# Spreading the normalisation roots over channels by fp32 products on 32-row tiles

## The chip, the cores and the metric

One Trainium2 chip, one core. The metric is the device time in microseconds of one execution. Before the change three runs took 287.61, 288.06 and 288.07 us (median 288.06).

## The reference, cut to what matters

Input x is (8, 64, 24, 24) in fp32: 8 images, 64 channels, 576 pixels. Five times the network normalises each pixel over its 64 channels:

```python
def _ln_c(v, eps=1e-06):          # over channels; _ln_t is the same over tokens, eps=1e-05
    m = jnp.mean(v, axis=1, keepdims=True)
    s = jnp.var(v, axis=1, keepdims=True)
    return (v - m) / jnp.sqrt(s + eps)

x = x + _L0_conv_ref(_ln_c(x), ...)   # LN 0, then gram products of 32 channels, a 1x1 convolution
t = _to_tokens(x)
t = t + _L0_ffn_ref(_ln_t(t), ...)    # LN 1, routed mixture of experts, and LN 2 on its output
x = _from_tokens(t, x)
x = x + _L1_conv_ref(_ln_c(x), ...)   # LN 3, 3x3 convolution
t = _to_tokens(x)
t = t + _L1_ffn_ref(_ln_t(t), ...)    # LN 4, mixture of 8 experts, top 2
```

What the change touches is the factor 1 / sqrt(s + eps): one number for each pixel, by which all 64 channels of the pixel are multiplied.

## The kernel before, in words

Data lie as 128 partitions (two images of 64 channels) by 2304 columns (4 pairs of images, 576 pixels each). The columns are cut into six chunks of 384 (`BANK`), and each chunk's statistics into three pieces of 128 columns (`STATS`, `STAT`). For LN i and chunk c the steps are:

- `center` (PE, L511): a product with a 128 x 128 matrix takes the mean away and leaves the chunk in a PSUM bank; ScalarE writes its square to Q and a copy to D.
- `root` (PE, L545): small products with `piece_mean` give the variances of a batch of one to three chunks (`BATCHES`, L132). Chunk j of a batch has the 32 rows from 32 j on: statistic k of image half h is row 2k + h there, and once more 16 rows further on. The 128 columns are the pixels of a piece.
- the root itself: ScalarE takes the square root (L860) and VectorE the reciprocal (L1052) in most batches; two batches (LN 2's first and LN 4's second) use a series of nine VectorE operations (L1057 to L1067). The result is the tile `roots`.
- `high_and_low` (VectorE, L1070 to L1073): two operations that split a root into a part rounded to fp32r and the rest. The first 16 rows of each 32 hold the one, the last 16 the other, in the tile `rows` of type fp32r. The second operation releases `inverted`, for which TensorE waits.
- `spread` (PE, L549 to L569): for one chunk three products, one for each piece. The stationary operand is `stat_sel` (96 rows by 128 columns, ones in the rows of that chunk and piece, both halves of its 32 rows, so that the two parts are added in PSUM), the moving one is `rows` (96 by 128, fp32r). The result is the root of each pixel in all 64 channels.
- `spread` (DVE, L1075 to L1106): VectorE multiplies that with the copy D, chunk by chunk, and releases `normed`.

`stat_sel` is built at the start by GpSimd: a memset (L969) and three copies (L976), for which the first spread waits. VectorE clears `rows` (L1019).

The order of the work is written out by hand: `ORDER` (L183) holds one list for PE, one for ACT and one for DVE, and `order` (L224) turns it into calls. Nothing is planned at run time; every engine works its list strictly in turn and waits on semaphores. In PE's list the spreads stand one chunk at a time, 30 in all, in 17 places: next to centrings, to `warm` and `unread` (products whose results nobody uses, L529 and L519, put where TensorE would stand idle), between steps of the first mixture (`hidden0` L695, `down0` L713), between convolutions (L740), and between steps of the second mixture (`hidden` L785, `down` L808; "mix n" in the list is the next n of these). The banks that a batch's chunks lie in differ (`LN_BANK`, `ln_bank`), except that the third chunk of some batches takes the bank of the first and waits for its multiplication.

Who waits for the spreads: VectorE's multiplication; after LN 0 `amplify` (L580) and the gram products; after LN 1 the router; after LN 2 the centring of LN 3 (L511); after LN 3 the convolution (L740); after LN 4 the logits (L754) and `hidden` (L785).

Of the kernel before, what the change touches and what calls it, by code (L numbers as in the profile page):

```python
# [173 lines left out]
def second_mixture():  # L174
# [3 lines left out]
    for n in range(0, STEPS, 2):  # L178
# [6 lines left out]
        unread 9, center 0 0, center 0 1, root 0 0, center 0 2, center 0 3, spread 0 0, root 0 1, amplify 0, center 0 4, center 0 5, spread 0 1, spread 0 2,  # L185
        l1 0, root 0 2, amplify 1, turned 0, spread 0 3, spread 0 4, spread 0 5, turned 1, turned 2, l1 1, products 0 0, products 0 1, amplify 2, turned 3,
# [3 lines left out]
        root 1 0, products 5 2, products 5 3, spread_l1 4, spread 1 0, spread_l1 5, spread 1 1, spread 1 2, fc 4, fc 5, center 1 3, center 1 4, center 1 5,  # L190
        root 1 1, root 1 2, warm 2, spread 1 3, spread 1 4, unread 3, spread 1 5, warm 2, route_logits, warm 2, route_loads, warm 2, route_picks, warm 4,
        hidden0 0, weights, unread 5, hidden0 2, bias, down0 0 0, hidden0 4, down0 0 1, hidden0 6, down0 1 0, hidden0 8, down0 1 1, hidden0 10, root 2 0, down0 2 0, hidden0 12, down0 2 1, spread 2 0, spread 2 1, hidden0 14, spread 2 2,
        center 3 0, center 3 1, center 3 2, down0 3 0, down0 3 1, root 3 0, unread 3, root 2 1, spread 3 0, spread 3 1, spread 3 2, conv 0,
        spread 2 3, spread 2 4, conv 1, center 4 0, spread 2 5, center 3 3, center 4 1, center 4 2, center 3 4, root 4 0, center 3 5, unread 3, root 3 1,
        spread 4 0, spread 4 1, warm 2 1, spread 4 2, mix 1, logits 0 0, logits 0 1, mix 1, logits 0 2, mix 7, turn_all 0, spread 3 3, spread 3 4,
        spread 3 5, mix 1, conv 2, mix 2, conv 3, mix 4, center 4 3, center 4 4, mix 2, center 4 5, mix 4, root 4 1, mix 6, spread 4 3, spread 4 4,
# [43 lines left out]
def build(nc, x, early_in, mix0_in, late_in, gates_hbm, out):  # L240
# [4 lines left out]
    with ctx:  # L245
# [3 lines left out]
        def sem(name):  # L249
            return ctx.enter_context(nc.semaphore(name))  # L250
# [23 lines left out]
        high = sb("high", [32 * GCH, STAT], F32R)  # L274
        rows = sb("rows", [32 * GCH, 6 + GROUPS, STAT], F32R)
        stat_sel = sb("stat_sel", [32 * GCH, GCH, STATS, 128], F32R)
# [74 lines left out]
        rows_zero, sel_zero, sel_done = sem("rows_zero"), sem("sel_zero"), sem("sel_done")  # L351
# [121 lines left out]
        def _(pe):  # L473
# [75 lines left out]
            def spread(i, c):  # L549

                b = batch_of(i, c)
                cs = BATCHES[i][b]
                if (i, c) == (0, 0):
                    pe.wait_ge(rows_zero, 1)
                    pe.wait_ge(sel_done, GCH)
                pe.wait_ge(LN[i]["inverted"], b + 1)
                if i != 2:
                    pe.wait_ge(LN[i]["copied"], cs[-1] + 1)
                if (i, c) == (2, GCH):
                    pe.wait_ge(LN[3]["normed"], GCH)  # L560
                if i == 3 and c >= GCH:
                    pe.wait_ge(gT_done, 3)
                k = same_bank(i, c)
                if k in cs:
                    pe.wait_ge(LN[i]["normed"], k + 1)
# [401 lines left out]
        def _(pool):  # L967
            pool.dma_start(X[0:64, PIX:2 * PIX], xv[1, 0]).then_inc(second_x, 16)
            pool.memset(stat_sel[:, :, :, :].bitcast(F32), 0.0).then_inc(sel_zero, 1)  # L969
            pool.memset(img[:, :, :].rearrange("p b n -> p (b n)"), 0.0).then_inc(img0, 1)  # L970
            pool.wait_ge(sel_zero, 1)
            pool.wait_ge(img0, 1)
            pool.wait_ge(rows_ld, 16)
            for j in range(GCH):
                one = slice(32 * j, 32 * j + 32)
                pool.tensor_copy(stat_sel[one, j], E("stat_rows")[one].rearrange("p (k m) -> p k m", k=STATS)).then_inc(sel_done, 1)  # L976
            pool.wait_ge(sel_done, GCH)
# [37 lines left out]
        def _(ve):  # L1015
# [3 lines left out]
            ve.memset(rows[:, :, :].bitcast(F32), 0.0).then_inc(rows_zero, 1)  # L1019
            ve.wait_ge(rows_zero, 1)  # L1020
# [25 lines left out]
            def root_(i, b):  # L1046
# [20 lines left out]
                then(ve.scalar_tensor_tensor(out=y, in0=work[:, :], scalar=5.0, in1=y, op0=ALU.add, op1=ALU.mult), root)  # L1067
                high_and_low(i, b, n, y)
# [388 lines left out]
```

## Time and profile before

| what | us |
|---|---|
| median of three runs | 288.06 |
| span of the profiled execution, first to last instruction | 284.1 |
| that span against the median of the runs | 3.96 less |
| TensorE busy (products) | 269.6 |
| VectorE busy | 157.7 |
| ScalarE busy | 144.0 |
| GpSimd busy | 34.0 |

The profile gives the profiled execution by its span; a time of its own with what lies around it is not listed. In a timeline row the columns are: start, length, engine, line, operation, what is written from what, shape (rows by columns of the stationary operand, then rows by columns of the moving one), and how many instructions run into one another in the row; in brackets idle time ahead of it and what ended it. Times are us from the span's start. A matmul's record includes the time until its last result is written, 0.2 to 0.3 us, so that consecutive records overlap, and start differences tell how long the array is held. The granted clock of TensorE is 1.000 as a mean over the span.

### The profile page before, as it was taken

How to read it: one execution, taken by the hardware profiler on the slowest of the kernel's cores; microseconds unless marked ns; L12 is line 12 of the kernel's file. 1: busy time of each engine (PE TensorE's matmuls, PEld its weight loads, DVE VectorE, ACT ScalarE, POOL GpSimd, SP SyncE). 2: the span in 40 equal slices, each digit the busy share in tenths (PEclk: the TensorE clock that was granted, in tenths of full speed). 3: DMA queues.
4: the chain of work that ended last, by engine and by line, in shares of the span. 5: the costliest groups of instructions: out<-in, count | busy, mean ns of one | idle time of the engine just before them, and what ended most of it. 6: DMA issues, size and time to landing. Idle time of an engine off the chain costs nothing.

```text
span 284.1 us, 6438 instructions
## 1 busy us (share of the span) xinstructions
PE 269.6 (95%) x2456; PEld 138.9 (49%) x2456; DVE 157.7 (56%) x363; ACT 144.0 (51%) x231; POOL 34.0 (12%) x75
## 2 busy tenths in 40 slices
PE   8899899999899898999989999999999999999993
PEld 6464333345664456657356434533444444444672
DVE  5576987886753375546735148473344444443444
ACT  3643343535368565056612445265555656666671
POOL 6224546300026100000000000000000000000000
PEclk9999999999999999999999999999999999999999
DMA  7726868670000000000029980000876900800010
GB/s 192 287 50 179 224 201 231 198 268 0 0 2 1 2 1 2 2 0 2 0 41 203 208 156 0 2 0 14 178 157 134 201 0 3 163 24 0 2 40 21
DMA packets 11566, 24.09 MB, mean 85 GB/s; under 512 B 2192, under 2 KB 4400, under 8 KB 11408
## 3 DMA queue, kind: packets, MB, share of 16 engines
q1 hardware_dynamic: 9808, 19.19, 27.5%
q0 software_dynamic: 1328, 3.84, 5.4%
q10 hardware_dynamic: 400, 0.66, 0.8%
q8 instruction: 20, 0.33, 0.5%
q14 instruction: 10, 0.08, 0.1%
HBM read 14.73 MB, written 1.33 MB: 57 GB/s over the span
## 4 chain that ended last, share of the span: by engine, by line
PE 82%; DVE 9%; issue 3%; ACT 3%; DVEq 1%; ACTq 0%
PE PS L785 22%; PE PS L808 22%; PE PS L740 6%; PE PS L615 5%; PE PS L511 5%; PE PS L567 3%; PE PS L545 3%; PE PS L713 2%; PE PS L695 2%; PE PS L519 2%; PE PS L604 2%; DVE h L1141 2%; PE PS L754 2%; PE PS L580 1%; DVE roots L1052 1%
## 5 line engine op out<-in xcount | busy, mean ns | idle before, releaser
L785 PE MATMUL PS<-N,late 64*64 64x512 f32 (+1 forms) x640 | 70.6, 550 | 0.0
L951 ACT ACTIVATE amp<-PS,late 128x1024 f32<-128x1024 f32 (+1 forms) x40 | 39.1, 1025 | 34.4 <-PE PS L785 34.4
L951 ACT ACTIVATE h<-PS,late 128x1024 f32<-128x1024 f32 (+1 forms) x40 | 39.1, 1025 | 29.4 <-PE PS L785 29.4
L785 PEld LDWEIGHTS PS<-N,late 64*64 64x64 f32 x640 | 26.1, 132 | 33.1 <-issue 32.1
L808 PE MATMUL PS<-amp,late 64*64 64x512 f32 (+1 forms) x320 | 35.3, 548 | 0.0
L808 PE MATMUL PS<-h,late 64*64 64x512 f32 (+1 forms) x320 | 35.0, 548 | 0.0
L1316 DVE SCALAR_TENSOR_TENSOR D<-PS,late,moved 128x512 f32<-128x512 f32 (+1 forms) x24 | 14.8, 657 | 28.5 <-PE PS L808 22.9
L1316 DVE SCALAR_TENSOR_TENSOR D<-PS,late,gB_odd 128x512 f32<-128x512 f32 x16 | 11.3, 747 | 28.9 <-PE PS L808 28.9
L1322 DVE TENSOR_TENSOR X<-D,X 128x512 f32<-128x512 f32 (+1 forms) x40 | 25.3, 633 | 2.1
L411 POOL DMA_DIRECT2D moved<-amp x40 | 19.7, 497 | 22.3 <-DMA moved<-amp 12.9
L849 ACT ACTIVATE Q<-PS 128x384 f32<-128x384 f32 x24 | 11.6, 489 | 20.9 <-PE PS L511 20.8
L808 PEld LDWEIGHTS PS<-h,late 64*64 64x64 f32 x320 | 13.8, 133 | 16.3 <-issue 15.6
L1141 DVE TENSOR_TENSOR h<-moved,amp 128x384 f32<-128x384 f32 x40 | 19.8, 546 | 3.2 <-PE PS L615 2.9
L808 PEld LDWEIGHTS PS<-amp,late 64*64 64x64 f32 x320 | 13.5, 133 | 15.7 <-issue 14.3
L615 PE MATMUL PS<-h,early 128*64 128x384 f32 x96 | 19.8, 507 | 1.2 <-DVE h L1141 1.0
L511 PE MATMUL PS<-X,early 128*128 128x384 f32 x48 | 19.7, 533 | 0.3 <-DVE N L1080 0.3
L740 PE MATMUL PS<-img,late 64*64 64x288 f32 x288 | 18.4, 404 | 0.6 <-issue 0.6
L567 PE MATMUL PS<-rows,stat_sel 96*128 96x128 f32 x90 | 14.3, 288 | 2.2 <-DVE yraw L1300 0.9
L567 PEld LDWEIGHTS PS<-rows,stat_sel 96*128 96x128 f32 x90 | 11.7, 190 | 8.1 <-issue 5.6
L740 PEld LDWEIGHTS PS<-img,late 64*64 64x64 f32 x288 | 11.8, 132 | 6.8 <-issue 2.0
L934 ACT ACTIVATE amp<-PS,w2b1sel 128x576 f32<-128x576 f32 x16 | 11.0, 734 | 5.0 <-PE PS L695 4.8
L874 ACT ACTIVATE amp<-PS,bnw 128x384 f32<-128x384 f32 x12 | 7.4, 665 | 11.9 <-PE PS L580 11.9
(154 smaller groups left out, 295.0 us busy)
## 6 DMA issues: line engine op xcount, KB each, us to landing
gB_odd<-gates_hbm SPq DMA_DIRECT2D x4, 1024.0 KB, 13.8
moved<-amp SPq DMA_DIRECT2D x40, 96.0 KB, 3.3
moved<-amp POOLq DMA_DIRECT2D x35, 96.0 KB, 3.0
moved<-gates_hbm SPq DMA_DIRECT2D x4, 512.0 KB, 7.4
moved<-gates_hbm SPq DMA_DIRECT2D x2, 1024.0 KB, 9.8
late<-late_in SPq DMA_DIRECT2D x1, 1852.0 KB, 7.6
moved<-gates_hbm SPq DMA_DIRECT2D x4, 256.0 KB, 5.6
mix<-mix_in SPq DMA_DIRECT2D x1, 897.0 KB, 8.9
```

The source lines that it names most:

```text
L411: queue.dma_start(moved[MID * s:MID * s + rows, n % SLOTS, :, :], amp[64 * (s // 2) + d:64 * (s // 2) + d + rows, c, :, :]).then_inc(lande ...
L511: pe.matmul(psum(ln_bank(i, c)), E("center"), X[:, chunk(c)], start=True, stop=True).then_inc(LN[i]["centered"], 1)
L567: mm = pe.matmul(PS[:, ln_bank(i, c), k * STAT:(k + 1) * STAT], stat_sel[:, cs.index(c), k], rows[:, ROWS_AT[i] + b, :], start=True, stop= ...
L615: mm = pe.matmul(PS[64 * half:64 * half + 64, Y_BANK[c % 2], 0:BANK], w, gram[:, 2 * (t % 2) + half, :], start=t == 0, stop=t == GT - 1, s ...
L740: mm = pe.matmul(PS[o:o + 64, 2 * CONV_PAIR[p] + j, 0:HALFPIX], w[q, tap, :], iv[q, j * ROWS + dy:j * ROWS + dy + ROWS, dx:dx + WD], start ...
L785: mm = pe.matmul(PS[64 * r:64 * r + 64, 2 * ring(n) + half, 0:w], L("w1")[rows, u:u + 64], N[rows, a:a + w], start=True, stop=True, skip_g ...
L808: mm = pe.matmul(PS[64 * half:64 * half + 64, down_bank(m) + r, 0:w], L("w2")[rows, u:u + CH], hid(n, half)[rows, 0:w], start=b == 0, stop ...
L849: act.activation(cols(Q, c), psum(ln_bank(i, c)), ACT.Square).then_inc(LN[i]["squared"], 1)
L951: act.activation(h2[n // 2 % 2][:, 2 * (n % 2):2 * (n % 2) + 2, 0:w], pair(ring(n), w), ACT.Gelu, bias=L("b1")[:, BLOCKS * g + b:BLOCKS * ...
L1141: ve.tensor_tensor(gram[:, 2 * (t % 2) + half, :], src, amp[:, c, half, :], ALU.mult).then_inc(gram_done, 1)
L1316: ve.scalar_tensor_tensor(out=tmp[r][:, 0:w], in0=PS[:, down_bank(m) + r, 0:w], scalar=L("b2")[:, e:e + 1], in1=gB[q % 2][:, e, 0:w], op0= ...
L1322: ve.tensor_tensor(X[:, a:a + w], tmp[r][:, 0:w], X[:, a:a + w], ALU.add).then_inc(o_add, 1)
```

## The change

The roots go to TensorE as fp32 values straight from `roots`; there is no rounding and no split. A spread's product contracts only the 32 rows of its own chunk, rows 32 j to 32 j + 31 of both operands, so it runs on a 32-row tile of the array. All chunks of one call are computed in one loop, statistic by statistic, chunk after chunk within a statistic, so that products on different row tiles and into different banks follow each other directly. The stationary operand is read straight from the loaded constants (`stat_rows`), of which only the first 16 rows of each 32 now hold ones. `stat_sel`, `rows` and `high` go, with their memsets and copies.

```diff
-        spread 0 0, root 0 1, amplify 0, center 0 4, center 0 5, spread 0 1, spread 0 2,
-        l1 0, root 0 2, amplify 1, turned 0, spread 0 3, spread 0 4, spread 0 5, turned 1, ...
+        spread 0 0, root 0 1, amplify 0, center 0 4, center 0 5, spread 0 1 2,
+        l1 0, root 0 2, amplify 1, turned 0, spread 0 3 4 5, turned 1, ...
...
-        spread_l1 4, spread 1 0, spread_l1 5, spread 1 1, spread 1 2, fc 4, ...
+        spread_l1 4, spread 1 0 1, spread_l1 5, spread 1 2, fc 4, ...
...
-            def spread(i, c):
+            def spread(i, *cs):
-                b = batch_of(i, c)
-                cs = BATCHES[i][b]
-                if (i, c) == (0, 0):
-                    pe.wait_ge(rows_zero, 1)
-                    pe.wait_ge(sel_done, GCH)
+                b = batch_of(i, cs[0])
+                group = BATCHES[i][b]
+                pe.wait_ge(rows_ld, 16)
                 pe.wait_ge(LN[i]["inverted"], b + 1)
...
+                for c in cs:
+                    if same_bank(i, c) in group:
+                        pe.wait_ge(LN[i]["normed"], same_bank(i, c) + 1)
+                ones = E("stat_rows").rearrange("p (k m) -> p k m", k=STATS)
                 for k in range(STATS):
-                    mm = pe.matmul(PS[:, ln_bank(i, c), k * STAT:(k + 1) * STAT], stat_sel[:, cs.index(c), k],
-                                   rows[:, ROWS_AT[i] + b, :], start=True, stop=True, skip_group_check=True)
-                mm.then_inc(LN[i]["spread"], 1)
+                    for c in cs:
+                        at = slice(32 * group.index(c), 32 * group.index(c) + 32)
+                        mm = pe.matmul(PS[:, ln_bank(i, c), k * STAT:(k + 1) * STAT], ones[at, k], roots[at, ROWS_AT[i] + b, :],
+                                       start=True, stop=True, skip_group_check=True)
+                        if k == STATS - 1:
+                            mm.then_inc(LN[i]["spread"], 1)
...
-            pool.memset(stat_sel[:, :, :, :].bitcast(F32), 0.0).then_inc(sel_zero, 1)
...
-            for j in range(GCH):
-                one = slice(32 * j, 32 * j + 32)
-                pool.tensor_copy(stat_sel[one, j], E("stat_rows")[one]...).then_inc(sel_done, 1)
...
-            ve.memset(rows[:, :, :].bitcast(F32), 0.0).then_inc(rows_zero, 1)
-            ve.wait_ge(rows_zero, 1)
...
-                    then(ve.reciprocal(y, y), root)
-                    high_and_low(i, b, n, y)
+                    ve.reciprocal(y, y).then_inc(LN[i]["inverted"], 1)
...
-            def high_and_low(i, b, n, y):
-
-                then(ve.tensor_scalar(high[0:n], y, E("stat_low")[0:n], None, ALU.mult), root)
-                ve.tensor_tensor(rows[0:n, ROWS_AT[i] + b, :], y, high[0:n].bitcast(F32), ALU.subtract).then_inc(LN[i]["inverted"], 1)
```

PE's calls are now these 18, with the number of chunks in each: LN 0: 1, 2, 3; LN 1: 2, 1, 2, 1; LN 2: 2, 1, 2, 1; LN 3: 3, 2, 1; LN 4: 2, 1, 2, 1. The rest of PE's list, and the lists of ACT and DVE, are as they were.

## Rows read from the trace of the kernel before

**Rows 1.** The page: busy time of the engines, and the chain by engine.
```profile
PE 269.6 (95%) x2456; PEld 138.9 (49%) x2456; DVE 157.7 (56%) x363; ACT 144.0 (51%) x231; POOL 34.0 (12%) x75
...
PE 82%; DVE 9%; issue 3%; ACT 3%; DVEq 1%; ACTq 0%
```

**Rows 2.** Groups of TensorE by line and form: busy us, mean ns, idle before.
```profile
L511 PE MATMUL PS<-X,early 128*128 128x384 f32 x48 | 19.7, 533 | 0.3 <-DVE N L1080 0.3
...
L567 PE MATMUL PS<-rows,stat_sel 96*128 96x128 f32 x90 | 14.3, 288 | 2.2 <-DVE yraw L1300 0.9 <-DVE rows L1073 0.8 <-DVE img L1101 0.4
```

**Rows 3.** Timeline of TensorE: two 64-row tiles, full array, 8 rows, 16 columns.
```profile
12.04 0.92 PE L580 MATMUL PS<-N,early 64*128 64x384 f32 x4
12.88 1.56 PE L511 MATMUL PS<-X,early 128*128 128x384 f32 x4
...
79.15 0.39 PE L658 MATMUL PS<-pickd,mix 8*128 8x16 f32 x2 [0.33 <-DVE pickd L1193]
...
132.94 1.51 PE L754 MATMUL PS<-late,N 128*128 128x16 f32 x12
```

**Rows 4.** Timeline of VectorE, first batches of LN 0.
```profile
8.96 0.94 DVE L1052 RECIPROCAL roots<-roots 32x128 f32<-32x128 f32 x1 [2.04 <-ACT roots L860]
...
10.24 0.28 DVE L1073 TENSOR_TENSOR rows<-roots,high 32x128 fp32r<-32x128 f32 x1
11.33 0.56 DVE L1106 TENSOR_TENSOR N<-PS,D 128x384 f32<-128x384 f32 x1 [0.81 <-PE PS L567]
...
14.76 1.02 DVE L1106 TENSOR_TENSOR N<-PS,D 128x384 f32<-128x384 f32 x2 [0.67 <-PE PS L567]
```

**Rows 5.** Timeline of TensorE, amplify 1.
```profile
16.23 0.92 PE L580 MATMUL PS<-N,early 64*128 64x384 f32 x4
```

**Rows 6.** Timeline of VectorE and TensorE, LN 1, first batch.
```profile
63.72 0.54 DVE L1092 SCALAR_TENSOR_TENSOR N<-PS,D 128x384 f32<-128x384 f32 x1
...
64.78 0.86 PE L639 MATMUL PS<-N,early 128*128 128x384 f32 x2
```

**Rows 7.** Timeline of TensorE and VectorE, end of LN 1.
```profile
73.25 0.88 PE L519 MATMUL PS<-fill 128*128 128x128 f32 x6
...
74.92 0.54 DVE L1092 SCALAR_TENSOR_TENSOR N<-PS,D 128x384 f32<-128x384 f32 x1
```

**Rows 8.** Timeline of TensorE and VectorE, LN 2's first pair.
```profile
100.91 0.88 PE L567 MATMUL PS<-rows,stat_sel 96*128 96x128 f32 x6
...
101.50 0.62 DVE L1080 SCALAR_TENSOR_TENSOR N<-PS,mix,D 128x384 f32<-128x384 f32 x1 [0.64 <-PE PS L567]
...
101.72 1.24 PE L695 MATMUL PS<-N,w1sel 64*128 64x288 f32 x8
```

**Rows 9.** Timeline of VectorE, LN 3's first batch.
```profile
111.72 1.55 DVE L1101 TENSOR_TENSOR img<-PS,D 128x384 f32<-128x384 f32 x4 [0.64 <-PE PS L567]
```

**Rows 10.** Timeline of TensorE, a single spread between centrings.
```profile
123.23 0.74 PE L567 MATMUL PS<-rows,stat_sel 96*128 96x128 f32 x3
123.81 1.18 PE L511 MATMUL PS<-X,early 128*128 128x384 f32 x3
```

**Rows 11.** Timeline of TensorE, LN 4's first batch and the mixture's first step.
```profile
129.91 0.89 PE L567 MATMUL PS<-rows,stat_sel 96*128 96x128 f32 x6
130.63 1.08 PE L529 MATMUL PS<-early,fill 128*128 128x256 f32 x4
...
131.92 1.09 PE L785 MATMUL PS<-N,late 64*64 64x512 f32 x8
```

**Rows 12.** Timeline of TensorE, LN 3's last chunk.
```profile
145.44 0.52 PE L567 MATMUL PS<-rows,stat_sel 96*128 96x128 f32 x3 [0.41 <-DVE img L1101]
145.89 1.09 PE L808 MATMUL PS<-amp,late 64*64 64x512 f32 x8
```

**Rows 13.** Timeline of TensorE, LN 4's last chunk.
```profile
179.22 0.55 PE L567 MATMUL PS<-rows,stat_sel 96*128 96x128 f32 x3
179.70 0.66 PE L808 MATMUL PS<-amp,late 64*64 64x512 f32 x4
```

More of the change, by code:

```diff
@@ L184 @@
     "PE": """
-        unread 9, center 0 0, center 0 1, root 0 0, center 0 2, center 0 3, spread 0 0, root 0 1, amplify 0, center 0 4, center 0 5, spread 0 1, spread 0 2,
-        l1 0, root 0 2, amplify 1, turned 0, spread 0 3, spread 0 4, spread 0 5, turned 1, turned 2, l1 1, products 0 0, products 0 1, amplify 2, turned 3,
+        unread 9, center 0 0, center 0 1, root 0 0, center 0 2, center 0 3, spread 0 0, root 0 1, amplify 0, center 0 4, center 0 5, spread 0 1 2,
+        l1 0, root 0 2, amplify 1, turned 0, spread 0 3 4 5, turned 1, turned 2, l1 1, products 0 0, products 0 1, amplify 2, turned 3,
         l1 2, products 0 2, products 0 3, spread_l1 0, spread_l1 1, products 1 0, amplify 3, products 1 1, products 1 2, products 1 3, products 2 0, l1 3,
@@ L193 @@
[L193 to L196, printed above, removed]
+        root 1 0, products 5 2, products 5 3, spread_l1 4, spread 1 0 1, spread_l1 5, spread 1 2, fc 4, fc 5, center 1 3, center 1 4, center 1 5,
@@ new lines @@
+        root 1 1, root 1 2, warm 2, spread 1 3 4, unread 3, spread 1 5, warm 2, route_logits, warm 2, route_loads, warm 2, route_picks, warm 4,
+        hidden0 0, weights, unread 5, hidden0 2, bias, down0 0 0, hidden0 4, down0 0 1, hidden0 6, down0 1 0, hidden0 8, down0 1 1, hidden0 10, root 2 0, down0 2 0, hidden0 12, down0 2 1, spread 2 0 1, hidden0 14, spread 2 2,
+        center 3 0, center 3 1, center 3 2, down0 3 0, down0 3 1, root 3 0, unread 3, root 2 1, spread 3 0 1 2, conv 0,
+        spread 2 3 4, conv 1, center 4 0, spread 2 5, center 3 3, center 4 1, center 4 2, center 3 4, root 4 0, center 3 5, unread 3, root 3 1,
@@ L197 @@
+        spread 4 0 1, warm 2 1, spread 4 2, mix 1, logits 0 0, logits 0 1, mix 1, logits 0 2, mix 7, turn_all 0, spread 3 3 4,
+        spread 3 5, mix 1, conv 2, mix 2, conv 3, mix 4, center 4 3, center 4 4, mix 2, center 4 5, mix 4, root 4 1, mix 6, spread 4 3 4,
         mix 4, spread 4 5, mix 2, logits 1 0, logits 1 1, logits 1 2, mix 8, turn_all 1, mix 118,
@@ L1066, in root_ @@
                                              op0=ALU.add, op1=ALU.mult), root)
-                then(ve.scalar_tensor_tensor(out=y, in0=work[:, :], scalar=5.0, in1=y, op0=ALU.add, op1=ALU.mult), root)
-                high_and_low(i, b, n, y)
-            def high_and_low(i, b, n, y):
-                then(ve.tensor_scalar(high[0:n], y, E("stat_low")[0:n], None, ALU.mult), root)
-                ve.tensor_tensor(rows[0:n, ROWS_AT[i] + b, :], y, high[0:n].bitcast(F32), ALU.subtract).then_inc(LN[i]["inverted"], 1)
+                ve.scalar_tensor_tensor(out=y, in0=work[:, :], scalar=5.0, in1=y, op0=ALU.add, op1=ALU.mult).then_inc(LN[i]["inverted"], 1)
             def spread(i, c):
@@ L1379, in packed @@
     piece_mean = np.zeros((2, 64, STATS, 2, 16), np.float32)
[L1380 removed]
+    stat_rows = np.zeros((4, 32, STATS, 2, 64), np.float32)
     for k in range(STATS):
@@ L1383, in packed @@
             piece_mean[half, :, k, :, 2 * k + half] = 1 / CH
-            stat_rows[:, :, 2 * k + half, k, half, :] = 1
+            stat_rows[:, 2 * k + half, k, half, :] = 1
     l1_sum = np.zeros((128, PIECES, 32), np.float32)
```

22 lines of the change are left out of this document (3 added, 19 removed).

## The prediction

> **What bounds the kernel now.** I read three views, in this order. The engine table and the chain of waits first: TensorE is busy 269.6 of 284.1 us, and 82% of the chain that ended last is its work, 9% VectorE's [rows 1]. So a pass added to TensorE's queue is paid in full unless it falls into one of the queue's waits. Then the groups by form: the centring has 24 products on record as 48 instructions, so an fp32 product is two passes here, while the spread's 90 products (30 chunks by 3 statistics) are 90 instructions, one pass each, since they are fp32r [rows 2]. Then the timeline around each of the 17 places where spreads stand now, because what a place costs hangs on what stands before and behind it and on who waits for the first chunk.
>
> **Prices.** A pass that loads 128 columns: twelve passes over only 16 columns take 1.51 us [rows 3] and six over 128 columns 0.88 [rows 7], so six more add 0.63; three more spread passes add 0.33 (0.88 against 0.55) [rows 8, 13]. I take 0.112; the load of 128 columns sets it, not the columns streamed. A product with 8 rows, which needs a 32-row tile, runs its two passes in 0.39 with its tail [rows 3], like a full-array one, so fewer rows save nothing.
> Side by side: four passes of 384 columns on two 64-row tiles take 0.92, four on the full array 1.56 [rows 3], so two are hidden and a pass is 0.32. From 12.04 to 12.88 the array is held 0.84, which is 0.64 and 0.20. This 0.20 is what a change of tile shape costs in fp32: 0.09 to drain, 0.10 for a first load that nothing hides. The one-pass spread pays 0.14 (0.48 for three passes, 0.81 for six, between tiled neighbours) [rows 8, 13], and next to full-array work almost nothing.
> The Trainium skill (TensorEngine Tiling (Array Packing), Key Properties) says that changing the tiling mode drains the engine; the rows agree, with 0.09. By that rule alone, without the exposed load, each new change would be priced at 0.09, and the 17 added changes would cost about 1.7 us less.
>
> **The new block.** Every call, of one, two or three chunks, is 6 rounds of 0.112 and a change of 0.20: 0.87. Against today: a pair between tiled neighbours 0.81, a single one 0.48, a triple 1.15. Where a neighbour is full-array work, the block adds a change that isn't there now, 0.20 in front and 0.15 behind (the work behind a one-pass spread waits 0.05 more for its first load today: 0.86 for two passes at 64.78 [rows 6]). So a single block costs TensorE 0.39 to 0.72, a pair 0.06 to 0.35, a triple saves 0.28 or costs nothing. The calls are 8 single, 8 double, 2 triple. And the first chunk of a block is now complete after 0.66 and a tail of 0.28, where three passes took 0.34 and the same tail: VectorE, which takes the chunks in turn, starts 0.3 to 0.4 later.
>
> **What it gives back.** After each of 12 roots two VectorE operations go, with the releases between them: the reciprocal ends at 9.90, the rows at 10.52, so 0.62 [rows 4]. It counts only where the array is free by then.
>
> **Place by place, in us on the end:**
> LN 0. First chunk: roots ready at 9.90 instead of 10.52. TensorE is free at 9.94 (the centring before it), starts at 10.01, ends its block so that VectorE multiplies at 10.99, not 11.33: 0.34 earlier [rows 4]. At 14.15 the array is then busy until 13.94, not waiting for rows; the pair changes shape first and its results come at 14.97, where VectorE started at 14.76 [rows 4]: 0.25 late. Its next work, the maximum for l1, is what amplify 1 waits for, with about 0.2 of release steps: 16.43 instead of 16.23 [rows 5]. The triple adds 0.04 (0.34 saved, two changes in). Sum +0.24.
> LN 1. The pair at 62.7 is no longer late for its roots, and VectorE starts chunk 0 at 63.70, against 63.72 [rows 6]; so the single one behind, which waits for that bank, starts at 64.40 as now, and holds the array 0.87 instead of 0.36 up to fc 4 at 64.78, plus fc 4's first load [rows 6]: +0.54. At 72.5 the pair, six unread passes at 73.25 and a single one now share a shape; after it there are three changes: 72.60, 73.47, 74.34, results at 75.28. VectorE was ready for the last chunk at 74.92 [rows 7], and the router chain follows it: +0.39. (The 0.98 that VectorE saves on two roots is not used.)
> LN 2. At 100.91 [rows 8] the array was free at 100.61, so 0.21 is won, but the pair's results come at 101.64 and VectorE's six operations from 101.50 on [rows 8] set the centring: +0.17.
> LN 3. The triple behind root 2 1 can't start before 111.11 whatever the roots do; results at 112.05, so VectorE starts at 112.09 instead of 111.72 [rows 9], and the convolution waits for its second chunk: +0.37.
> Between convolutions, +0.06 for a pair. At 123.23 a single block between centrings [rows 10]: two changes and 0.34 of passes, +0.72.
> LN 4. From 129.91 to 131.92 stand a pair, four warm passes and a single one [rows 11]: 2.01 today; 0.87, 1.06 (0.86 [rows 11] and a change) and 0.87 then: +0.78.
> LN 3, second half. At 144.17 a pair waits for VectorE's copy of the gates, as now; its first result is 0.41 later, the single one waits for the product of that result and starts at 145.85 instead of 145.44, and holds the array 0.86 instead of 0.45 [rows 12]: +0.83.
> In the second mixture: a pair +0.06, a single one 0.87 for 0.48 [rows 13]: +0.39.
> Sum: 0.24 + 0.54 + 0.39 + 0.17 + 0.37 + 0.06 + 0.72 + 0.78 + 0.83 + 0.06 + 0.39 = 4.55.
>
> **At nothing.** The memsets and copies of the selector tile on GpSimd (1.1 and 1.5 us) and of the row tile on VectorE (0.9): they lie beside the first loads and the first centring; GpSimd's next duty that anyone waits for, half_sel, waits for its own load. The new wait for the ones is long met; it can cost TensorE's sequencer one more step of 0.1 where a block is released late, three places, which I leave to the range. The matrix of ones is no larger.
>
> The span becomes 288.6. The profile gives no run time of its own beside its span; the median of the runs stands 3.96 over the span, and I keep that: **292.6 us**, 1.6% slower. 0.2%, or 0.58 us, is about what a measurement of this kernel can tell from no change.
>
> **Rivals.** *Absorbed* (0.10): the delays of VectorE's first chunk or the changes don't add up, because a wait behind them (moves by DMA in the first stage, gates in the last) had room. For it: the terms at 14.15, 100.91, 111.13 and 144.17 are waits, 0.20 + 0.17 + 0.37 + 0.41; against it: each is followed by work that today starts right at its release. With them and half the changes gone, +2: 290.1.
> *Faster* (0.05): the place is the release of the block by the roots. VectorE's rows end about 0.05 ahead of the first pass at seven places (14.15, 18.40, 62.86, 72.53, 74.01, 100.91, 111.13). If the array is really idle there and a change into 32-row tiles is free, 0.62 comes back at seven places, 4.3, against 8 x 0.34 - 2 x 0.34 = 2.0 of passes: -2.3, 285.8. It decides at 0.29 per place. Against it: five of the seven stand right behind work that ends within 0.1 of it.
> *One tile after another* (0.07): nothing here runs three row tiles with 128 columns each. If they queue, 8 pairs add 6 passes and 2 triples 12: 72 x 0.112 = 8.1, 300.7.
> *Loads not hidden inside a tile* (0.03): five of six loads per block come out, 18 x 5 x 0.10 = 9.0, 301.6. Against it: the same row group's loads are hidden in every full-array series, 0.112 a pass. The Trainium skill (TensorE: Matmul & The Clock Gate, Part 3, The mechanism) says that a load runs under a matmul only where the row groups differ; this rival is that rule.
> *It isn't felt* (0.03), within 0.58.
>
> **How the numbers follow.** The forecast as described has 0.72 and by itself spans 291.2 to 294.2 (a third off either way for changes and release steps). The range takes in Absorbed and the case of triples alone queueing (2 x 12 x 0.112 = 2.7, 295.3): 289.5 to 295.6. Slower 0.92, same 0.03, faster 0.05.
>
> **What would show it.** 180 spread passes in place of 90, in 6 rounds about 0.11 apart with 2 or 3 starts within 0.01; 0.09 to 0.10 between the columns' end of the work before and the first pass; VectorE's first multiplication at 10.99, and at 112.1 plus what has come before. Span at the start of the mixture (131.92 today) at 135.2; the last steps unchanged. Wrong would be: rounds of 0.22 or 0.34, gaps of one pass in front of a block, or a time at 131.92 that is equal or earlier.

## The result, and the profile after

The changed kernel takes 292.98 us (median of 291.99, 292.13, 293.82 and 295.94) against 288.03 of the kernel before, measured beside it; the ratio taken over the executions (not that of the two medians, which is 1.0172) is 1.0196, with a 95% interval of 1.0139 to 1.0253. Measured once more it was 292.69 and 1.0202 [1.0152, 1.0252]. It is slower; whether by more or less than 2% the intervals leave open. 292.6 and the range 289.5 to 295.6 had been predicted. Every ratio in this document leaves out the executions that are more than 1.5% above the fastest of the same kernel (3 of 10 with one pass and the parts kept, 1 of 12 with one pass and one part on tiles, 1 of 6 with the singles on the full array, 3 of 70 of the kernel before), while medians and means hold them all.

The page of the changed kernel, and its groups by form for the spread; these answer to [rows 1, 2]:

```profile
span 290.2 us, 6581 instructions
PE 275.5 (95%) x2546; PEld 142.0 (49%) x2546; DVE 150.6 (52%) x338; ACT 144.0 (50%) x231; POOL 31.4 (11%) x71
...
PE 80%; DVE 5%; ACT 5%; DMA 4%; issue 3%; SPq 1%; POOL 0%; DVEq 0%; ACTq 0%
...
L564 PE MATMUL PS<-roots,early 32*128 32x128 f32 x180 | 16.7, 286 | 1.7 <-DVE yraw L1281 0.9 <-DVE img L1082 0.7 <-DVE N L1073 0.2
```

There are 180 spread passes for 90, TensorE is busy 5.9 us longer and the span is 6.1 longer; VectorE is busy 7.1 less, and its share of the chain was 9% and is now 5%; how little of that reaches the end is measured below (1.3 to 1.6 us). The profiled execution took 291.99 for a span of 290.2. In every run listed for any kernel here 1.8 to 1.9 us lie around the span, so the profiled execution of before (span 284.1) took about 285.9 and was a quick one, 2.1 below its median.

The timeline of TensorE at the places of [rows 4 to 13]:

```profile
10.16 0.90 PE L564 MATMUL PS<-roots,early 32*128 32x128 f32 x6
10.99 0.85 PE L541 MATMUL PS<-Q,early 128*32 128x128 f32 x12
...
14.14 0.94 PE L564 MATMUL PS<-roots,early 32*128 32x128 f32 x12
15.01 0.54 PE L587 MATMUL PS<-amp,early 128*32 128x96 f32 x16
...
16.44 0.92 PE L578 MATMUL PS<-N,early 64*128 64x384 f32 x4 [0.25 <-DVE rl L1096]
...
125.32 0.93 PE L564 MATMUL PS<-roots,early 32*128 32x128 f32 x6
126.18 2.85 PE L507 MATMUL PS<-X,early 128*128 128x384 f32 x8
...
135.11 1.09 PE L783 MATMUL PS<-N,late 64*64 64x512 f32 x8
...
149.01 0.90 PE L564 MATMUL PS<-roots,early 32*128 32x128 f32 x6 [0.71 <-DVE img L1082]
149.84 1.45 PE L806 MATMUL PS<-amp,late 64*64 64x512 f32 x8
151.05 5.95 PE L738 MATMUL PS<-img,late 64*64 64x288 f32 x72
156.81 1.90 PE L783 MATMUL PS<-N,late 64*64 64x512 f32 x16
```

A block, single, double or triple, holds the array 0.83 to 0.88, unless the work behind it waits for something else. The starts of the pair at 101.81 are 0, 0.007, 0.214, 0.220, 0.325, 0.332, 0.437, 0.444, 0.549, 0.555, 0.660 and 0.667: six rounds, 0.21 for the first and 0.11 for the others, as "What would show it" asks. The first block starts 0.61 earlier than before and `amplify` 1 still starts 0.21 later. Of this 0.21, 0.14 were there before any spread: the first sums product of LN 0 starts at 7.85 here and at 7.71 before.

VectorE's first multiplications behind LN 0's pair and LN 3's triple, against 14.76 and 111.72 in [rows 4, 9]:

```profile
15.11 1.02 DVE L1087 TENSOR_TENSOR N<-PS,D 128x384 f32<-128x384 f32 x2 [1.88 <-PE PS L564]
...
113.36 0.82 DVE L1082 TENSOR_TENSOR img<-PS,D 128x384 f32<-128x384 f32 x2 [1.65 <-PE PS L564]
```

Setting each start beside that of the same instruction before gives the time lost by place, and its cumulated prediction:

| start before | what | lost so far | predicted |
|---|---|---|---|
| 16.23 | `amplify` 1 | 0.21 | 0.20 |
| 72.53 | second part of LN 1 | 0.80 | 0.78 |
| 75.89 | router | 1.12 | 1.17 |
| 103.44 | centring of LN 3 | 1.28 | 1.34 |
| 112.91 | convolution 0 | 1.65 | 1.71 |
| 123.81 | centring behind the single block | 2.37 | 2.49 |
| 131.92 | second mixture | 3.19 | 3.27 |
| 145.89 | mixture step behind LN 3's last chunk | 3.95 | 4.10 |
| 146.80 | convolution 2 | 4.25 | 4.10 |
| 151.16 | mixture step behind convolution 2 | 5.65 | 4.10 |
| 179.70 | last step behind a spread | 6.08 | 4.55 |

Up to 149.84 the forecast holds within 0.15. Then 1.69 us come at a place where nothing was changed: one mixture step is 0.30 longer and convolution 2 is 1.40 longer than before. The table by stretches, in which the column behind the engines is the granted clock:

```profile
146.00:148.00 2.00, 1.14 (x26) 0.91 (x21) 0.55 (x1) 0.15 (x1) 0.00 (x0) 1.00 0.00 0
148.00:150.00 2.00, 1.29 (x16) 1.01 (x16) 1.14 (x4) 0.00 (x0) 0.00 (x0) 1.00 0.19 37
150.00:152.00 2.00, 2.00 (x16) 0.81 (x16) 0.51 (x1) 0.00 (x0) 0.00 (x0) 0.61 0.33 74
152.00:154.00 2.00, 2.00 (x24) 1.17 (x20) 0.00 (x0) 0.00 (x0) 0.00 (x0) 0.54 0.77 147
```

The clock fell from its level of 2.4 GHz to that of 1.2 GHz for most of 150 to 154 us, after a stretch in which TensorE was busy 2.43 of 4.00 us. The time lost is 2 x (1 - 0.61) + 2 x (1 - 0.54) = 1.70 us, which is the 1.69 found by place. The same stretch of the kernel before, 142 to 146, has 2.73 busy of 4.00 and no fall:

```profile
142.00:144.00 2.00, 1.31 (x26) 0.59 (x18) 0.53 (x1) 0.96 (x1) 0.00 (x0) 1.00 0.00 0
144.00:146.00 2.00, 1.42 (x13) 1.27 (x17) 1.11 (x5) 0.00 (x0) 0.00 (x0) 1.00 0.17 32
```

So of the span's 6.08, 1.69 is the clock, 0.14 the later start ahead of any spread, and the rest, 4.25, the change's own work (4.39 with that start).

### The profile page after: what moved, and what is told of

Its sections match the earlier page's. It is cut to its first block, busy times and chain, and to the rows that moved or that the text cites. A ratio compares the mean times of both kernels' runs of the same rounds, so it can differ in the third digit from the quotient of the medians.

```text
span 290.2 us, 6581 instructions
## 1 busy us (share of the span) xinstructions
PE 275.5 (95%) x2546; PEld 142.0 (49%) x2546; DVE 150.6 (52%) x338; ACT 144.0 (50%) x231; POOL 31.4 (11%) x71
## 3 DMA queue, kind: packets, MB, share of 16 engines
HBM read 14.73 MB, written 1.33 MB: 55 GB/s over the span
## 4 chain that ended last, share of the span: by engine, by line
PE 80%; DVE 5%; ACT 5%; DMA 4%; issue 3%; SPq 1%; POOL 0%; DVEq 0%; ACTq 0%
PE PS L783 22%; PE PS L806 22%; PE PS L738 7%; PE PS L564 5%; PE PS L507 4%; PE PS L613 3%; PE PS L711 3%; DMA moved<-amp 3%; PE PS L541 3%; PE PS L693 2%; DMA X<-x_in 2%; PE PS L752 1%; PE PS L602 1%; ACT amp L872 1%; ACT Q L847 1%
## 5 line engine op out<-in xcount | busy, mean ns | idle before, releaser
L738 PE MATMUL PS<-img,late 64*64 64x288 f32 x288 | 19.7, 426 | 1.2 <-issue 1.2
L564 PE MATMUL PS<-roots,early 32*128 32x128 f32 x180 | 16.7, 286 | 1.7 <-DVE yraw L1281 0.9
L564 PEld LDWEIGHTS PS<-roots,early 32*128 32x128 f32 x180 | 13.4, 186 | 8.6 <-issue 8.4
L738 PEld LDWEIGHTS PS<-img,late 64*64 64x64 f32 x288 | 12.5, 141 | 8.5 <-issue 4.1
```

The source lines that it names most:

```text
L738: mm = pe.matmul(PS[o:o + 64, 2 * CONV_PAIR[p] + j, 0:HALFPIX], w[q, tap, :], iv[q, j * ROWS + dy:j * ROWS + dy + ROWS, dx:dx + WD], start ...
```

## The experiments

Each was measured beside the kernel before, whose median was 287.19, 287.80, 287.95 and 287.42 us in the four groups of runs (13, 29, 17 and 11 runs). As a fall of the clock proved to come in some runs and not in others, the last column takes it out: the mean over a kernel's runs, each less (1 - its mean granted clock) x its span. That is an estimate, and it takes out too much where the clock is low behind TensorE's last work, as here in the profile of "one pass, one part, tiles":

```profile
284.30:286.30 2.00, 0.00 (x0) 0.00 (x0) 0.00 (x0) 0.00 (x0) 0.00 (x0) 0.57 0.26 66
```

Of the 6.0 us that the column takes from this run, 0.9 cost nothing. The standard error of the column is 0.1 for the kernel before, 0.2 to 0.35 for those with ten or twelve runs, and 0.3 to 0.6 for those with four or six.

| kernel | median | ratio to before, interval | mean clock | mean without falls |
|---|---|---|---|---|
| before (70 runs) | 287.5 | | 0.9975 | 286.8 |
| changed (10) | 292.7 | 1.0202 [1.0152, 1.0252] | 0.9922 | 290.9 |
| one chunk per call | 296.55 | 1.0370 [1.0293, 1.0448] | 0.9855 | 292.6 |
| fp32 on the full array | 294.42 | 1.0278 [1.0231, 1.0325] | 0.9982 | 294.0 |
| singles on the full array | 293.18 | 1.0151 [1.0081, 1.0221] | 0.9928 | 291.1 |
| one pass, parts kept, tiles | 286.57 | 0.9989 [0.9944, 1.0034] | 0.9931 | 285.7 |
| one pass, one part, tiles | 286.77 | 0.9967 [0.9940, 0.9995] | 0.9888 | 283.6 |
| one pass, one part, full array | 286.91 | 0.9987 [0.9956, 1.0017] | 0.9941 | 285.3 |
| changed, step moved (10) | 290.6 | 1.0132 [1.0102, 1.0162] | 0.9980 | 290.2 |
| before, step moved | 288.11 | 1.0030 [1.0000, 1.0061] | 0.9975 | 287.4 |
| tiles, parts kept, step moved | 286.97 | 0.9979 [0.9949, 1.0010] | 0.9958 | 285.6 |
| changed, idle time filled | 292.78 | 1.0187 [1.0127, 1.0248] | 0.9935 | 291.2 |

(Of the two kernels run twice the ratio is that of the second time.)

### Are the chunks side by side worth anything?

```diff
-        ..., spread 0 1 2, ... spread 0 3 4 5, ...
+        ..., spread 0 1, spread 0 2, ... spread 0 3, spread 0 4, spread 0 5, ...
```
and so for all 18 calls: each chunk's six passes are issued one after the other, on the same tiles.

> The changed kernel with one chunk per call again, in the order of before (30 calls), still fp32 on 32-row tiles. My theory (each pass on its own costs 0.112 us of the array, chunks of a batch run side by side in the changed kernel): 8 pairs get 6 passes more, 2 triples 12, 8.1 us, of which some 1.9 fall into waits for VectorE at 101 and 111 us; so 6.2 over the changed kernel (5.4 to 7.0), about 299. Rival (the changed kernel's passes are not really side by side, or the array is not what is short): under 2 us over it.

The timeline at LN 2's pair:

```profile
102.56 1.26 PE L564 MATMUL PS<-roots,early 32*128 32x128 f32 x12
103.75 1.24 PE L693 MATMUL PS<-N,w1sel 64*128 64x288 f32 x8
```

The pair holds the array 1.19 instead of 0.87; seven of the eight pairs cost these 0.32 on the end, and LN 0's triple 0.65; LN 3's triple at 113 and its pair at 152 stand in waits and cost nothing. The starts of the twelve passes show why: 102.56, .77, .89, .89, 103.00, .10, .11, .22, .22, .33, .44, .55. The second chunk's first passes start while the first chunk's last ones go on. Work on different row tiles overlaps even where it is issued one chunk after the other, though only by about half: 1.19, between the 0.87 side by side and the 1.54 that follow below for the full array. At the start of the mixture this kernel is 1.40 behind the changed one, and without falls its mean is 1.7 behind. The rest of its 3.9 in the medians is the clock: its profiled execution has a fall of twice the length (0.87, 0.50 and 0.78 in the three stretches of 4 us from 136 on), worth 3.4, at another place than the changed kernel's. The expected 6.2 is refuted, and with it the full price of the prediction's rival "one tile after another".

### Is it the tiles that cost, or the passes?

```diff
-                        mm = pe.matmul(..., ones[at, k], roots[at, ROWS_AT[i] + b, :], ...)
+                    mm = pe.matmul(..., stat_sel[:, cs.index(c), k], roots[:, ROWS_AT[i] + b, :], ...)
```
fp32 in two passes as in the changed kernel, one chunk per call, but on the full array with the zero-padded selector of before.

> Fp32 roots, two passes, one chunk per call, no high and low parts, but on the full array: the stationary operand is the selector tile of before in fp32 with zeros in the other chunks' rows. Against x_serial only the tile shape differs. Theory: 17 places lose changes of shape, 9 in front and 8 behind at 0.2 us each, 3.4, of which 3 show: 296.2 (295.4 to 297). Rival (changes of shape cost nothing on the end): equal to x_serial within 0.5.

```profile
103.01 1.60 PE L565 MATMUL PS<-roots,stat_sel 96*128 96x128 f32 x12
104.55 0.76 PE L693 MATMUL PS<-N,w1sel 64*128 64x288 f32 x4
...
127.71 0.83 PE L565 MATMUL PS<-roots,stat_sel 96*128 96x128 f32 x6
128.38 2.10 PE L509 MATMUL PS<-X,early 128*128 128x384 f32 x6
```

A pair holds the array 1.54 here, 0.35 more than on tiles one after the other: on the full array its passes start 0.112 apart, all but the first. A single chunk between full-array work holds it 0.67, six times 0.112, where it is 0.86 on a tile. Without the falls this kernel is 1.4 behind that with one chunk per call on tiles, not 3.0 ahead, and in the profiles it is 1.05 behind at the start of the mixture: I had taken the tiles for serial. The medians, 294.42 and 296.55, say the opposite of that, and only because one kernel's runs have falls (0.9855) and the other's don't (0.9982).

### One pass on the tiles

```diff
-                                       ones[at, k], roots[at, ROWS_AT[i] + b, :], ...
+                                       ones[at, k], rows[at, ROWS_AT[i] + b, :], ...
...
-                    ve.reciprocal(y, y).then_inc(LN[i]["inverted"], 1)
+                    then(ve.reciprocal(y, y), root)
+                    high_and_low(i, b, n, y)
```
The calls of the changed kernel, but the two fp32r parts of before: one pass for each product.

> High and low parts kept as before (fp32r, one pass, two VectorE operations per root), but on 32-row tiles with a batch's chunks side by side and the changed kernel's calls. Theory (what costs is the second pass, with the late first chunk that it brings): the passes of a pair fall from 6 to 3 rounds and of a triple from 9 to 3; by place -0.4 in LN 0, +0.15 at 64, -0.3 at 117, +0.3 at 123, 0 at 130, -0.3 at 175: 0.7 under the kernel before, 287.3 (286.5 to 288.5). Rival (the tile shape is what costs): 290 or more.

```profile
100.31 0.55 PE L568 MATMUL PS<-rows,ones_r 32*128 32x128 f32 x6 [0.23 <-DVE rows L1067]
100.79 0.51 PE L697 MATMUL PS<-N,w1sel 64*128 64x288 f32 x2
...
122.66 0.55 PE L568 MATMUL PS<-rows,ones_r 32*128 32x128 f32 x3
123.14 1.24 PE L511 MATMUL PS<-X,early 128*128 128x384 f32 x3
```

A block holds 0.48. Against before a pair gives back 0.14 to 0.34 where it shows (here 100.91 to 101.72 was 0.81) and LN 0's triple 0.41, while a single chunk next to a centring costs 0.29 or 0.30; where a pair and a single one stand close together, at 72 and 130, they cancel. The second mixture starts 0.62 earlier, of which 0.38 had been there at the first sums product, 7.33 for 7.71. Without falls the mean is 0.8 under that of the kernel before in its own group (285.7 for 286.5), as expected; with them it isn't distinguished from it. The tile shape and the order of the calls are not what made the change slow.

### The second pass alone

```diff
-                    then(ve.reciprocal(y, y), root)
-                    high_and_low(i, b, n, y)
+                    ve.reciprocal(rows[0:n, ROWS_AT[i] + b, :], y).then_inc(LN[i]["inverted"], 1)
```
in the kernel above: it is the changed kernel with one pass for two. The low part of each root is left out, so it is less exact.

> The changed kernel with everything but the second pass: 32-row tiles, chunks side by side, no two VectorE operations after a root, but the roots rounded once to fp32r and one pass for each product (the low part of each root is left out). It isolates what full fp32 costs: 3 rounds of 0.112 in each of 17 blocks and 0.06 of load that nothing hides, 6.7 us where all of it is on the path, less where a block waits for its roots or for VectorE anyway. Theory: the start of the second mixture (135.11 in the changed kernel) comes 5 to 6 us earlier, at 129 to 130, and the time is 285.0 (span 281.8 at a clock of 1.000; one fall of the clock, as the unsplit full-array version had behind 134 us, would add 1.7). Rival: the second pass hides in waits and the cost of the changed kernel is its tile shapes; then the start is not before 132.

```profile
100.18 0.55 PE L568 MATMUL PS<-rows,ones_r 32*128 32x128 f32 x6
100.68 1.24 PE L697 MATMUL PS<-N,w1sel 64*128 64x288 f32 x8
...
122.53 0.54 PE L568 MATMUL PS<-rows,ones_r 32*128 32x128 f32 x3
123.00 1.24 PE L511 MATMUL PS<-X,early 128*128 128x384 f32 x3
```

Against the changed kernel the work behind a block comes 0.37 to 0.39 earlier at nearly every place (at LN 0's three blocks, at 73, 75, 102, 113, 119, 125, 132, 134, 180 and 185 us), whether the block is single, double or triple: three rounds of 0.112 and 0.05. Only at 64.6 (0.18) and 103.9 (0.02) does most of it vanish; at the latter the work behind then waits for VectorE. The mixture started at 131.17, 3.95 earlier: the places up to there give 4.8, a little less than the 5 to 6 expected, an earlier start 0.62, and a fall of the clock at 63 to 67 us took back 1.5. Of the pair and the single chunk at 147 and 149 together only 0.42 shows. Summed over the whole kernel the places give 6.0 us, where 17 x 0.387 would be 6.6. The means without falls differ by 290.9 - 283.6 = 7.3, of which up to 0.9 can be what the column takes out too much here. The result itself gains only 1.2 us on the kernel before, as eleven of its twelve runs have a clock of 0.994 or less.

### What the two VectorE operations are worth

```diff
-                    then(ve.reciprocal(y, y), root)
-                    high_and_low(i, b, n, y)
+                    ve.reciprocal(rows[0:n, ROWS_AT[i] + b, :], y).then_inc(LN[i]["inverted"], 1)
```
in the kernel before.

> The kernel before, with its full-array fp32r spreads one chunk at a time, but the roots rounded once to fp32r: the low part of each root is left out, and with it VectorE's two operations after each root. It prices what the change gives back (0.62 us of VectorE after each of 12 roots). Theory, from the alignment of the changed kernel: it counts only where TensorE waits for roots: about 0.6 in LN 0's first batch, 0.1 to 0.3 at each of three or four further places; 1.4 us under the kernel before, span about 282.7, ratio 0.995. Rival: the roots are on the path at all seven places where rows end just ahead of a first pass, 4.3 us, ratio 0.985, and the change loses more in its passes than was worked out.

```profile
134.00:138.00 4.00, 4.00 (x22) 1.64 (x26) 2.95 (x11) 2.33 (x3) 0.00 (x0) 0.58 0.00 0
```

From 102 us to the fall everything is 1.58 earlier than before, 0.28 of it from an earlier first sums product; then the fall, from 134.6 to 138.1, takes 1.69, a wait takes up 0.11 of that, and the span is 284.1, to the tenth that of before. Eleven of twelve runs have a clock of 0.994 or less (before: 22 of 70). Without falls it is 1.5 faster, with them 0.9 in the medians. The 1.4 of the expectation are there: 1.3 by place, 1.5 in the means.

### The price of a change of tile shape

```diff
+                if i and len(cs) == 1:
...
+                        mm = pe.matmul(..., stat_sel[:, group.index(c), k], roots[:, ROWS_AT[i] + b, :], ...)
```
in the changed kernel: seven single chunks go to the full array, with the same number of passes.

> The changed kernel, but its seven single-chunk calls of LN 1 to LN 4 are fp32 products on the full array with a zero-padded selector of 96 rows; pairs and triples stay on 32-row tiles side by side. It prices the change of tile shape by itself: the number of passes is the same. Theory (0.20 in front of a block, 0.15 behind it, where the neighbour is full-array work): the calls at 64.61, 75.06 and 125.32 lie between full-array work and give back 0.35 each, the one at 103.85 gives 0.15 behind it, the one at 134.25 gives 0.20 in front, the two in the second half nothing: 1.4 us in all, each seen at its place, ratio 1.015. Rival: the 0.39 to 0.72 of a single chunk is another thing than the change of shape (its length, its release); then the places keep their times within 0.1.

```profile
65.40 0.91 PE L566 MATMUL PS<-roots,stat_sel 96*128 96x128 f32 x6 [0.38 <-DVE N L1094]
66.14 0.81 PE L647 MATMUL PS<-N,early 128*128 128x384 f32 x2
...
125.70 0.83 PE L566 MATMUL PS<-roots,stat_sel 96*128 96x128 f32 x6
126.37 2.75 PE L509 MATMUL PS<-X,early 128*128 128x384 f32 x8
```

Only two of seven places answer: 0.28 at 75.1 (of which the router's chain gives 0.09 back) and 0.28 at 125.3, 0.09 of it ahead of the block and 0.19 in it and behind it. At 65.4 the block waits for VectorE (0.38 idle, 0.17 in the changed kernel), and at 104.3 and 134.5, next to one tiled neighbour, nothing moved by more than 0.06. In the second half, with tiled work on both sides, nothing was to be expected; the place at 186.8 shows nothing, and the one at 149 lies in a fall of the clock. At 104.3 and 134.5 the tiled neighbour isn't the whole reason: with fp32 on the full array throughout, the same two calls hold the array 0.77, against 0.87 and 0.86 on tiles. What hides the difference in this run wasn't followed up. So the change of shape is real and costs 0.28 to a lone block between full-array work, where I had 0.35, and by place about 0.5 us came out in this way, not 1.4. The means without falls (291.1 for 290.9) are too coarse to show it.

### The clock

```diff
-        turn_all 0, spread 3 3 4, spread 3 5, mix 1, conv 2, ...
+        turn_all 0, spread 3 3 4, mix 1, spread 3 5, conv 2, ...
```
One step of the mixture is moved into the idle time ahead of LN 3's last chunk, in the changed kernel.

> The changed kernel with one step of the second mixture moved in front of LN 3's last spread (at 148 us), where TensorE waits for VectorE. Theory: the wait is filled (0.75 us back) and the granted clock, which showed 0.61 and 0.54 from 150 to 154 us in the changed kernel's profile and made the convolution there 1.4 us longer, stays at 1.00: 2.1 under the changed kernel's profiled span of 290.2, so 288.1. Rival (the clock falls because of the 32-row tiles themselves, not because of the waits): a fall remains in the trace and the gain is 0.7.

```profile
146.88 0.94 PE L564 MATMUL PS<-roots,early 32*128 32x128 f32 x12 [0.85 <-DVE yraw L1281]
147.75 1.09 PE L806 MATMUL PS<-amp,late 64*64 64x512 f32 x8
148.77 0.93 PE L564 MATMUL PS<-roots,early 32*128 32x128 f32 x6
150.44 2.90 PE L738 MATMUL PS<-img,late 64*64 64x288 f32 x44 [0.74 <-DVE img L1082]
...
150.00:152.00 2.00, 1.56 (x28) 1.23 (x32) 0.30 (x1) 0.00 (x0) 0.00 (x0) 1.00 0.56 118
```

The span is 288.2 as expected, but not by the parts that the next expectation names, 1.4 and 0.7, so the agreement of the number is luck. By place they are 0.48 from a quicker start (there before the move) and 1.69 from the clock, 0.30 of it in the mixture step and the rest in the convolution; the move itself costs 0.2, as convolution 2 now waits 0.74 for the chunk's multiplication. The same move in the kernel before:

> The kernel before with one mixture step moved ahead of the last spread of LN 3 (one edit in TensorE's list). Theory: in the changed kernel this move was worth 2.1 us, of which about 1.4 was the fall of the granted clock to the 1.2 GHz level behind the thin stretch and 0.7 the idle time in front of the spread; in the kernel before the clock did not fall, and only the idle 0.41 to 0.45 in front of this spread is filled: span about 0.4 to 0.5 under the kernel before, ratio 0.998, mean clock 1.000. Rival: the move gains by another way (order of banks, transfers), then it is worth about 2 us here as well.

```profile
144.85 1.09 PE L808 MATMUL PS<-amp,late 64*64 64x512 f32 x8
145.87 0.55 PE L567 MATMUL PS<-rows,stat_sel 96*128 96x128 f32 x3
147.17 1.69 PE L740 MATMUL PS<-img,late 64*64 64x288 f32 x24 [0.74 <-DVE img L1101]
```

The step starts 0.93 earlier and convolution 2 then loses 1.40 behind the later chunk, 0.47 in all. By itself the move is a loss; it pays only by the falls that it prevents. On top of the one-pass tiles:

> High and low parts kept as in the kernel before, one fp32r pass on 32-row tiles with the chunks of a call side by side, and the mixture step moved ahead of the last spread of LN 3. If the two gains add up: 0.5 for the tiles and 0.4 to 0.7 for the move, about 1 us under the kernel before, ratio 0.9965, mean clock 1.000, and this is the fastest version so far. Rival: they don't add up, because with the pair done earlier the idle time is no longer there, and it is within 0.2 of the version without the move.

Beside the kernel before, its median is 0.83 lower, where that of the version without the move was 0.62 lower, and the two intervals overlap almost wholly. By place, with the starts taken off, it ends 0.42 ahead of the kernel before and the version without the move 0.59: the two gains don't add up. It isn't distinguished from the kernel before either.

The idle time filled with unread products, with the order of all other work kept:

```diff
-        turn_all 0, spread 3 3 4, spread 3 5, ...
+        turn_all 0, unread 3, spread 3 3 4, unread 2, spread 3 5, ...
```

> The changed kernel with five products added whose results nobody uses, three in the 0.86 us in which TensorE stands ahead of the pair of LN 3's second half and two in the 0.71 ahead of the single chunk behind it; the order of all other work is as it was. It tells a fall of the granted clock that follows idle time from anything that the changed order did in the run with the moved mixture step. Theory: the products fill the idle time (0.87 and 0.65 with a change of shape, so the chunks behind are at most 0.15 late), the granted clock stays at 1.00 from 150 to 154 us, and the mixture behind the third convolution starts 1.2 to 1.4 earlier than in the changed kernel (156.81): span 288.9 to 289.1, ratio 1.015. Rival: the fall has to do with the fp32 passes on small tiles as such; then it stays, and the span is 290.2 or more.

```profile
138.00:140.00 2.00, 2.00 (x18) 1.23 (x18) 0.90 (x3) 1.11 (x1) 0.00 (x0) 0.75 0.00 0
140.00:142.00 2.00, 2.00 (x16) 0.61 (x12) 1.76 (x8) 0.97 (x1) 0.00 (x0) 0.50 0.00 0
142.00:144.00 2.00, 2.00 (x20) 0.64 (x16) 1.79 (x7) 1.37 (x3) 0.00 (x0) 0.90 0.03 8
...
150.00:152.00 2.00, 1.93 (x19) 1.19 (x22) 1.09 (x4) 0.00 (x0) 0.00 (x0) 1.00 0.06 12
152.00:154.00 2.00, 2.00 (x40) 1.27 (x36) 0.00 (x0) 0.00 (x0) 0.00 (x0) 1.00 0.63 144
```

No fall at 150 to 154, and from there to the mixture step behind convolution 2 it gains 1.7 on the changed kernel. But there is one of the same 1.7 between 138 and 143, where the instructions are those of the changed kernel and TensorE had been busy without a break from 132 on. The start of this execution was 0.43 earlier than the changed kernel's, which is no gain of the filling. Its runs' clocks (0.993, 0.999, 0.988, 0.999, 0.988, 0.994) are hardly better than the changed kernel's.

Therefore both were run again:

> The changed kernel once more. Theory: up to the third convolution it is 3.2 to 4.3 us behind the kernel before, by place as in its first profile, and in some executions the granted clock falls to the lower level behind the stretch from 145 to 150 us, which costs 1.4 to 3 us more; then the runs stand 290.3 to 295, with a mean clock under 0.997 in those above 291. Rival: the fall was a single event; then the runs stand within 0.6 of 290.4 with a clock of 1.000, ratio 1.011.

Its clocks were 1.000, 0.994 three times and 0.988 twice; the profiled execution, again of 290.2, has the same fall at 150 to 154 and agrees with the first one at every place to 0.04, but for 0.20 in how the fall divides between the step and the convolution. The fall is no single event.

> The changed kernel with one mixture step moved ahead of the last spread of LN 3, once more, in more runs. The first time its four runs had mean clocks of 1.000, 0.996, 1.000 and 1.000, against 1.000, 0.999, 0.994 (four times), 0.988 (three times) and 0.983 in ten runs of the changed kernel; the version with five unread products had no fall behind 150 us, but one of the same 1.7 us behind 138. Theory: the moved step really keeps the clock; then most runs have 0.996 or more and the median is 290.5. Rival: falls come by chance in the stretch from 130 to 155 us, whatever stands in the idle time; then most runs have 0.994 or less and the median is 292 or more, as the changed kernel's.

Clocks of 1.000, 0.997, 0.997, 0.991, 1.000 and 0.999, median 290.79: with the moved step the clock holds in nearly every run (one of ten at 0.994 or less, against eight of ten of the changed kernel). Over ten runs each the changed kernel loses 2.3 us to falls and this version 0.6.

## Why the prediction was right, and where it was not

- **A second pass for every product, paid on TensorE: right.** The pass costs 0.112, and at fifteen of the eighteen calls a block costs 0.37 to 0.39 more, whether one, two or three chunks; the one-pass version on the same tiles shows it place by place.
- **Six rounds, whatever the number of chunks: right.** "One tile after another" was wrong, and more than that: even chunks issued one after the other overlap by half.
- **"Loads not hidden inside a tile": wrong.** Passes in one row group follow at 0.112, in the single blocks of this trace as in [rows 7]; and as passes over 16 columns [rows 3] follow no faster than those over 128, load and streaming don't add up. The Trainium skill (TensorE: Matmul & The Clock Gate, Part 3, The mechanism) says that a load runs under a matmul only where the row groups differ; the rounds of 0.112 speak against it here, and the measurement decides.
- **The change of tile shape: right in kind, too dear for a single block** between full-array work, 0.28 for 0.35: the 0.20 in front is there (0.10 before the first pass, 0.10 in the longer first round), behind it are 0.09 for 0.15. The Trainium skill (TensorEngine Tiling (Array Packing), Key Properties) has the drain that comes with a change of mode; the 0.09 ahead of the block agree, and the other 0.19 come on top of it, so a price by the drain alone would have been too low.
- **VectorE's late first chunk: right.** Behind the pair of LN 0 it is 0.35 late, the late start included (predicted 0.25), behind LN 3's triple 0.36 (113.36 - 111.72, less the 1.28 lost before; predicted 0.37). The very first chunk is multiplied at 11.10 (predicted 10.99), 0.11 late for a start that was 0.14 late. What the missing operations give back is 1.3 to 1.6 us, as the version without them shows.
- **The terms by place: right.** 4.25 for 4.55. The largest miss is LN 0 up to `amplify` 1, 0.07 for 0.20 once the late start of 0.14 is taken off; next is LN 3's second half, 0.75 for 0.83.
- **The sum had no term for the granted clock, and that is the step that failed.** I had read it as 1.000 in one profile and left it at that, while 22 of 70 runs of the kernel before have 0.994 or less. The change lowers it by 0.005 in the mean of the runs, 1.6 us (2.28 lost instead of 0.70), and in the profiled execution by 1.69. In the means 4.15 us are work and 1.6 clock, 5.7 in all, which is the measured ratio; the forecast of 4.55 stands on the first alone. That 292.6 lies so near to 292.98 is partly luck: the work was put 0.3 to 0.4 too high and the base, 288.06 in three runs, stood 0.5 above the 287.5 of seventy, which make up for half of the missing clock.
- **The offset of 3.96 was misread.** It is 1.8 around the span and 2.1 by which the profiled execution was quicker than the median. Since only the difference was added to the median, it did no harm.

Why the clock falls in one run and not in the next stays open. In the profiles falls stand behind stretches with idle time (at 150 us in the changed kernel, 144 in the one-pass one) and behind stretches without (at 134 in the unsplit one, 138 in the filled one), and ahead of TensorE's last work all but one (at 63 us in the one-pass kernel) lie between 134 and 156 us. Every version with tiled or unsplit spreads loses more to them than the kernel before, except the changed one with the step moved; fp32 on the full array, in four runs, has none to speak of. That the moved step keeps the clock is shown; that the idle time is the reason is not, as filling it with other products didn't do the same. A version that was surely better than the kernel before and computes the same was not found: the one-pass tiles with both parts are 0.8 faster without falls, but not with them (0.9989 [0.9944, 1.0034]).

## What to carry to other kernels

A dtype that doubles the passes of a small product (here up to 128 columns) is paid for in rounds of a weight load, not in columns, and small tiles side by side don't win it back for a single chunk, come out about even for a pair (0.87 for 0.81) and gained 0.02 at LN 0's triple. Where releases are followed at once by the next engine's work, a sum by place from single rows came out to 0.3 us in 4.3; beside it belongs a line for the clock, and one profile with a mean of 1.000 doesn't settle it. And a comparison of medians by less than 1% is to be read with the granted clock of every run beside it.

## What the runs showed of the hardware

- A fall of the clock lost 1.7 us in the profiles of the changed kernel, the filled one and the unsplit one, and 3.4 with the single chunks on the full array (0.64 and 0.51 in the two stretches of 4 us from 148 on) and with one chunk per call. Where it can be read by place, 1.5 to 1.7 of the 1.7 reach the work behind.
- Passes of two chunks on different row tiles, issued one chunk after the other, start interleaved: the twelfth 0.99 after the first, against 0.67 side by side and about 1.33 on the full array.
- The first sums product of LN 0 varies from run to run by up to 1.0 us (6.94 to 7.98 in these profiles), and much of what follows with it.
